# TensorE's order in a selection step: the next keys' row sums and first transposes ahead of the proof's product

## The edit

In TensorE's program of a step, `sum_keys(b + 1)` and the first two groups of `turn_keys(b + 1)` are issued ahead of `prove(b - 2)` instead of behind it. All waits stay as they are. Only steps 2 to 6 have both parts.

```diff
             def step(b):
-                if real(b - 2):
-                    prove(b - 2)
                 if real(b + 1):
                     sum_keys(b + 1)
                     turn_keys(b + 1, (0, 1))
+                if real(b - 2):
+                    prove(b - 2)
                 if b == 0:
                     for n in range(0, 3):
                         turn_weights(n)
```

## The computation

```python
k = _crucial_k(C)                       # 154 of 256
cm = jnp.moveaxis(channel_map, 1, 2)
_, topk_idx = jax.lax.top_k(cm, k)
mask = jnp.zeros((B, L, C), x.dtype).at[b_idx, l_idx, topk_idx].set(1.0)
crucial_channels = jnp.moveaxis(mask, 2, 1)
crucial_features = crucial_channels * x
subcrucial_features = (1.0 - crucial_channels) * x
...                                     # max and mean over channels, a convolution, two gates
x = x + _L0_xattn_ref(_layernorm(x, axis=-1), ctx_4096, ...)
x = x + _L0_ffn_ref(_layernorm(x, axis=-1), ...)
x = x + _L1_xattn_ref(_layernorm(x, axis=-1), ctx_4096)
x = x + _L1_ffn_ref(_layernorm(x, axis=-1), ...)
```

## Where the time went without the edit

| | before |
|---|---|
| time, median of 3 runs | 767.81 us (767.69 to 769.69) |
| profiled execution | 768.3 us, span 766.3 us |
| TensorE matmul busy | 615.6 us, 80% of the span |
| VectorE busy | 582.1 us, 76% |
| ScalarE busy | 357.7 us, 47% |
| GpSimd busy | 186.7 us, 24% |
| mean granted TensorE clock | 0.842 |

### One profiled run, no edit

One profiled execution on the slowest core, in us unless ns is written; L12 is line 12 of the kernel. 1 busy time (PEld: TensorE's weight loads), 2 busy tenths in 40 slices (PEclk: granted clock), 3 DMA queues, 4 the chain that ended last, 5 costly groups with the idle time before them and its releaser, 6 DMA issues.

```text
span 766.3 us, 12291 instructions
## 1 busy us (share of the span) xinstructions
PE 615.6 (80%) x3890; PEld 460.6 (60%) x3890; DVE 582.1 (76%) x1636; ACT 357.7 (47%) x993; POOL 186.7 (24%) x216
## 2 busy tenths in 40 slices
PE   5476875985754135568699999999999999999997
PEld 5466875985754135356557666756666666666643
DVE  2647879978989957866788887888878888767542
ACT  4478788598694136552532433334415323223100
POOL 1011224242332100122141142322421512324110
PEclk9998555555555556788799999999999999999999
DMA  8118121131000026140011120220311100200001
GB/s 307 54 57 161 60 111 56 56 111 56 0 2 1 0 92 238 55 166 1 1 56 56 56 97 14 82 82 0 109 55 55 55 28 30 83 1 29 28 28 55
DMA packets 30409, 49.49 MB, mean 65 GB/s; under 512 B 18688, under 2 KB 18688, under 8 KB 30352
## 3 DMA queue, kind: packets, MB, share of 16 engines
q1 hardware_dynamic: 30208, 48.32, 18.5%
q10 hardware_dynamic: 144, 0.52, 0.2%
HBM read 40.45 MB, written 8.39 MB: 64 GB/s over the span
## 4 chain that ended last, share of the span: by engine, by line
PE 48%; DVE 8%; issue 3%; ACT 3%; POOL 1%; DVEq 0%; POOLq 0%
PE bank L789 28%; PE q_small L789 5%; PE turned_ps L841 5%; PE f_small L789 2%; PE turned_ps L1041 2%; PE turned_ps L1047 2%; PE l_small L789 2%; DVE resid L1222 1%; DVE nq_st L819 1%; DVE resid L1308 1%; DVE nl_st L819 1%; ACT gate L1151 1%; DVE nq_lo L851 1%; DVE nf_lo L851 1%; ACT base_hi L1158 1%
## 5 line engine op out<-in xcount | busy, mean ns | idle before, releaser
L263 ACT ACTIVATE compared<-keys,lower 128x256 bf16<-128x256 f32 x256 | 125.9, 493 | 25.7 <-DVE lower L588 15.1
L789 PE MATMUL bank<-base_hi,nf_hi 128*128 128x512 f16 x256 | 97.1, 379 | 0.9 <-DVE resid L1222 0.9
L789 PE MATMUL bank<-base_lo,nf_hi 128*128 128x512 f16 x256 | 97.0, 379 | 0.0
L789 PE MATMUL bank<-base_hi,nf_lo 128*128 128x512 f16 x256 | 97.0, 379 | 0.0
L419 PE MATMUL aim_ps<-ones,c_in 128*128 128x1 f32 x224 | 48.7, 352 | 15.9 <-DVE lower L562 11.3
L439 PE MATMUL sums_ps<-ones,xn 128*128 128x1 f32 x256 | 55.0, 349 | 7.1 <-DVEq L658 4.4
L439 PEld LDWEIGHTS sums_ps<-ones,xn 128*128 128x128 f32 x256 | 55.5, 333 | 7.4 <-issue 7.4
L419 PEld LDWEIGHTS aim_ps<-ones,c_in 128*128 128x128 f32 x224 | 48.5, 332 | 16.7 <-issue 16.7
L1222 DVE SCALAR_TENSOR_TENSOR resid<-bank,resid 128x512 f32<-128x512 f32 (+1 forms) x64 | 42.3, 688 | 17.4 <-PE bank L789 17.4
L445 PE MATMUL sums_ps<-n_good,ones 128*128 128x1 f32 x16 | 4.6, 356 | 61.7 <-DVE steps_down L623 61.7
L1151 ACT ACTIVATE gate<-mask,coef,dcoef 128x128 f32<-128x128 uint8 (+1 forms) x128 | 50.8, 483 | 4.5 <-PE turned_ps L1047 3.7
(11 more groups left out here) (226 smaller groups left out, 1708.7 us busy)
## 6 DMA issues: line engine op xcount, KB each, us to landing
x_in<-in_x_dram SPq DMA_DIRECT2D x16, 512.0 KB, 4.3
resid<-in_x_dram SPq DMA_DIRECT2D x16, 512.0 KB, 4.1
q_c_in<-in_ctx_dram SPq DMA_DIRECT2D x16, 512.0 KB, 3.3
out_dram<-resid SPq DMA_DIRECT2D x16, 512.0 KB, 2.8
c_in<-in_ctx_dram SPq DMA_DIRECT2D x15, 512.0 KB, 6.2
b_in<-in_L_ffn_W_base_dram SPq DMA_DIRECT2D x8, 512.0 KB, 4.8
c_in<-in_ctx_dram ACTq DMA_DIRECT2D x1, 512.0 KB, 4.8
cruc<-in_L_ffn_A_dram SPq DMA_DIRECT2D x1, 512.0 KB, 8.7
```

The lines of the kernel that those rows point to most:

```text
L263: last = act.activation(compared[b % 2][:, u, :], keys[b % 3][:, u, :], ACT.Sign, bias=lower[b % 3][:, u:u + 1], accum_out=signs[b % 3][:, ...
L789: last = pe.matmul(acc, w, m, start=(first and n == 0), stop=(final and n == len(pairs) - 1))
```

## Expected

The prediction took VectorE to pace the selection steps, with TensorE waiting for it. Its terms, 6.5 + 5.1 - 2 = 9.6 us slower, led to a forecast of 777 us, between 772 and 781 us.

## On the chip

The edit cost 0.88% of the run time.

The changed kernel took 775.61 us (774.75 to 776.46, 4 runs) against 768.75 us for the kernel before (767.69 to 770.29, 4 runs): a ratio of 1.0088, with a 95% interval from 1.0063 to 1.0112, so it is about 7 us slower. The profiled execution took 776.46 us, with a span of 774.4 us against 766.3 us.

A forecast was written before the change was run, and what follows sets the result against it.

The forecast's parts named there:

- VectorE's settling sets the pace: Selection steps: VectorE paces the kernel, TensorE waits for it; the settling would wait for the later product, on VectorE's path.
- step 2 pays most: Selection, step 2: row sums start only at 72.40 us, settling moves 7.9 us later, 6.5 us taken as lost.
- steps 3, 4 and 6 pay 1.7 us each: Selection: the product would end 1.7 us after the old settling in each of these three steps, 5.1 us in all.
- step 5 gives back 2 us at most: Selection, step 5: earlier copied keys end VectorE's 2.97 us wait for ScalarE; the later product takes most back.
- The terms for steps 2 to 6: Selection: 6.5 us lost, 5.1 us lost and 2 us gained, summing to 9.6 us slower.
- The opposite case: Selection: issue waits swallow the delay, ScalarE freed every step; about 3 us gained, 765 us; faster by over 0.3%: 0.05.

## Looking back

### Why the prediction was right in its direction, and where its sum was off

The main cause of the 7 us is one step. In step 2 the proof's product came to stand behind row sums whose keys had not landed. TensorE waited 8.32 us for them, the product went from 69.36 to 81.61 us, and VectorE, which needs it to settle a batch, waited 9.10 us; from one aim (the first guess of a threshold, which VectorE writes once in a step) to the next the step took 38.34 us instead of 30.89 us, 7.45 of the 8.37 us by which the selection grew. Three runs show that this is the cause. With step 2 alone in the old order the kernel took 769.68 us, where the kernel before took 770.09 us. With step 2 alone in the new order it took 774.25 us. With the new order everywhere, but the keys of batch 3 requested ahead of sixteen small weight loads, it took 769.91 us, and the settling waited no more in that step. So the order costs this time only where the operands of what goes first come late. How much of it step 2 costs is less sure than the cause. Step 2 took 32.35 us with its old order kept and 32.75 us with the early keys, not 30.89 us as in the kernel before, because an unexplained idle time of VectorE in it was 4.66 and 4.75 us instead of 2.90 us; and with step 2 alone in the new order the loss was 4.16 us between the medians, not 6.86 us.

Point by point:

- That VectorE's settling sets the pace and would wait for the product: right. After the change it waited in each of the steps 2 to 6, 17.3 us in all, where it had not waited before.
- That step 2 pays most, with the row sums held until about 72.4 us, the settling 7.9 us later and 6.5 us of that kept: right in mechanism, too small in size. The settling came at 82.08 us, 8.35 us later, since the keys let the row sums start only at 73.05 us. VectorE's idle time behind the mask (a wait on issue, in which it waits for nothing that the profile shows) shrank from 2.90 to 1.79 us and hid 1.1 us, not 1.4 us. The step kept 7.45 us.
- That steps 3, 4 and 6 pay 1.7 us each, 5.1 us in all: they paid 1.30, 1.60 and 1.23 us, 4.1 us in all. The sum for step 3 itself comes to 1.8 us (103.9 - 102.12), not 1.7 us. The settling came 1.59 us later behind the aim in each of the three, and in steps 3 and 6 a shorter wait on issue hid 0.3 to 0.4 us of that. With the product put between the row sums and the transposes, and step 2 in the old order, the settling's waits fell to 0.56 us or less and the kernel took 765.76 us.
- That step 5 gives back 2 us at most: it gave back 1.13 us. VectorE's 2.97 us of waiting for ScalarE disappeared, because the keys were turned and copied earlier: ScalarE began to count 0.34 us behind the aim instead of 5.12 us. In their place 2.15 us of waiting for the product came in.
- What the sum missed: the stretch behind step 6 became 1.86 us shorter, though no instruction in it was moved. Most of it is two small VectorE instructions at the start of step 7 that had been stretched by GpSimd, as the last section shows.

The terms for steps 2 to 6 added up to 9.6 us, and these steps made 10.45 us; with the 1.86 us and the 0.22 us of an earlier first aim it was 8.37 us in the trace, and 775.61 - 768.75 = 6.86 us between the medians. The predicted 777 us was 1.4 us too high. That it came so near is in part luck. The predicted rise of 9.6 us was 2.7 us too large; it was added to 767.81 us and rounded down, while the kernel before took 768.75 us in the comparison. Step 2 was taken 0.95 us too small, steps 3 to 6 together 0.1 us too large, as about 1 us too much for steps 3, 4 and 6 and 0.87 us too much gain in step 5 cancelled, and the shorter end of the selection was left out. The opposite case, in which the waits on issue swallow the delay and ScalarE is relieved in every step, did not come: the wait on issue in step 2 hid 1.1 of 8.35 us, and only in step 5 did VectorE's wait for ScalarE end.

The Trainium skill, in "PSUM — Partial Sum Buffer", section "Engine vs sequencer instructions", says that TensorE's matmuls start and complete in program order. The trace agrees: VectorE had finished the product's input in step 2 at about 69 us (the instruction began at 68.85 us and takes 0.22 us), TensorE had nothing to run until 73.05 us, and the product ran only at 81.61 us.

The granted clock is not the cause. Its mean was 0.817 in the profiled run of the changed kernel and 0.842 before; another run of the changed kernel had 0.839 and took 775.34 us all the same. The row sums of step 2 took 6.96 us after and 6.95 us before.

### What to carry to other kernels

Before work is moved ahead of an instruction that another engine waits for, look up in each step when the operands of the moved work are there: an engine that waits on a late transfer also holds up everything behind it that was ready. Look at the first steps by themselves, as their loads queue behind the set-up. A small product with a waiting reader may go behind other work only as long as it ends before what that reader waits for anyway, which here left room for the row sums and not for the transposes as well: with the product between the two, and step 2 in its old order, its reader waited 0.56 us at most and the kernel took 765.76 us, where the kernel before took 770.09 us.

### What the runs showed of the hardware that was not expected

Two small VectorE instructions took longer while GpSimd worked. The timeline of all engines before, at the start of step 7:

```profile
210.47 2.40 POOL L363 TENSOR_SCALAR xn<-x_in,rstd_x,shift 128x1024 f32<-128x1024 f32 x2
210.75 0.98 DVE L620 TENSOR_TENSOR steps_down<-near 128x56 f32<-128x56 f32 x1
211.66 0.24 DVE L621 TENSOR_TENSOR pick<-order,rank 128x56 f32<-128x56 f32 x1
211.93 1.01 DVE L623 SCALAR_TENSOR_TENSOR steps_down<-steps_down,pick 128x56 f32<-128x56 f32 x1
```

And after, where GpSimd's two instructions are done by 220.78 us:

```profile
218.40 2.38 POOL L363 TENSOR_SCALAR xn<-x_in,rstd_x,shift 128x1024 f32<-128x1024 f32 x2
...
220.98 0.22 DVE L620 TENSOR_TENSOR steps_down<-near 128x56 f32<-128x56 f32 x1
...
221.36 0.22 DVE L623 SCALAR_TENSOR_TENSOR steps_down<-steps_down,pick 128x56 f32<-128x56 f32 x1
```

The first of the two (L620) runs in each of eight steps of the kernel before: in the four steps where it met GpSimd's instruction of line 363 it took 0.85 to 0.98 us, and 0.22 us in the four others. At the start of step 7 the two instructions took 1.99 us beside GpSimd and 0.44 us without it, which is 1.55 of the 1.86 us that the end of the selection gave back. The Trainium skill, in "SBUF — State Buffer", section "SBUF: two separate sides", says that a VectorE instruction with two inputs in SBUF and a GpSimd instruction that reads SBUF exclude each other for a whole instruction. The trace agrees: each stretched instruction ends at about the time one of GpSimd's two does.

The second surprise is the wait on issue of VectorE behind the mask, where it loads a value and branches. In step 2 it was 2.90 us before, 1.79 us after, 2.09 us with step 2 alone in the new order, 4.66 us with step 2 alone in the old order, 4.75 us with the keys early and 5.83 us with the product between the row sums and the transposes; in step 4 of the kernels before and after there was none. It was shortest, 1.79 and 2.09 us, where VectorE had just waited long for the product (9.10 and 7.94 us). What fills it was not tried and stays open.
